# Linear attention on one Trainium2 core: the making of the first MLP's ternary weights starts in segment 0 instead of segment 1

## The chip, the cores and the metric

The kernel runs on one core of one Trainium2 chip. The metric is the device time of one execution in microseconds (us). Before the change it is 1266.23 us, the median of three runs (1266.03 to 1268.11).

## What is computed

The reference sends x of shape (4, 1024, 256) through four blocks, each added to its input and layer-normalised: decayed linear attention, an MLP with ternary weights, softmax attention, and a second MLP with ternary weights. The change touches the first two. Cut to what matters:

```python
# linear attention: q, k, v, u = split(x @ W_qkvu.T); q, k = silu(q), silu(k)
kv_new = block_decay * kv + einsum(k * k_decay, v)           # state, chunk after chunk
out    = einsum(q * q_decay, kv) + einsum(einsum(q, k) * diag_decay, v)
y      = (u * rms_norm(out)) @ W_out.T
# ternary weights of the first MLP, by groups of 64 of one row
w = w_fp32.astype(bfloat16)
scale = clip(mean(abs(w_g)), 1e-8, None)
q = clip(round(w_g / scale), -1, 1)
w_used = w + ((q * scale) - w)
```

## The kernel before

The 4096 rows of x are 32 tiles of 128 rows. Four tiles make a **segment** of 512 rows, so there are eight segments, 0 to 7, and a batch is two of them. The linear attention stage is written as one list of steps, made by `linear_steps` (L135 to L205). Each engine walks the whole list in order and does its own part of each step: `linear_pe` (TensorE), `linear_act` (ScalarE), `linear_dve` (VectorE), `linear_pool` (GpSimd) and `linear_sp` (SyncE, which issues all the transfers). An engine never overtakes its own earlier step. They meet through semaphores only.

A segment has 16 places, n = 0 to 15 (two halves of the heads, four chunks of 128 rows, two parities). At each place the list holds, in this order: a `score` step two places ahead (TensorE multiplies the stacks of q and k, L582; VectorE multiplies by the decay into `scored`, L736), one piece of work of the next segment or of the one before, the `weigh` step of this place (TensorE, L596 and L600, needs `scored`), and then, if there is one, a phase of the ternary weights.

The pieces of the next segment are its projections: `qk` for q or k (TensorE L552, ScalarE L656 with SiLU and L659 as bf16 high part, GpSimd L793 for the remainder `rest`), `qk_rest` (ScalarE L663 for the middle part, GpSimd L798 for the low part), `u` and `v`, and `state` (L572, with the carried state updated on VectorE L730 and on GpSimd L814 and L817). The pieces of the segment before are its outputs: `ln` and `root` (ScalarE L388 and L688, VectorE L393, L399, L756), then four `y` (TensorE L618, VectorE L764, L381, L383). Segment 0 has no outputs beside it and part of segment 1's projections are done ahead of it; segment 7 has no projections beside it.

The three parts of q and k are stored to memory (L851) and read back as stacks (L864) by the `fetch` steps, at n = 7 and n = 15, for the next segment. SyncE waits in a `fetch` until the stores have landed and until TensorE has finished with the old stack. Behind the first of the two it issues the load of xT for the segment after next.

**The ternary weights.** They are made in 12 chunks of 128 x 512, eight of `w_gate_up` (into `w_first`) and four of `w_proj` (into `w_second`). Each chunk has four phases, two places apart:

- ("wb", "mag"): ScalarE rounds the loaded chunk to bf16 (L430), waiting for its load and for the end of the chunk before; VectorE takes the magnitude (L445).
- ("sum"): TensorE sums by groups (L435) into one of three banks that it shares with the projections; VectorE scales (L448); SyncE issues the load of the next chunk (L425), waiting until the present one was rounded.
- ("gate"): VectorE, for the first eight chunks also with a running maximum (L452, L455), then L456.
- ("sign", "add"): VectorE L459, L462, L464; GpSimd L477 and L479.

The load of chunk 0 is issued at the very start of the kernel. After the 48 phases come `quant_end`, a reduction over the partitions on GpSimd (L484), and five phases later `quant_factors`, five tiny operations on VectorE (L489 to L497). At eight phases a segment, chunks 0 and 1 are made in segment 1, 2 and 3 in segment 2, and so on to 10 and 11 in segment 6; `quant_end` stands at n = 0 of segment 7 and `quant_factors` at its n = 10. The first MLP begins after the stage has ended (`linear_over`, L875).

Of the kernel before, what the change touches and what calls it, by code (L numbers as in the profile page):

```python
# [134 lines left out]
def linear_steps():  # L135

    steps, rest = [], []

    def projections(s):
        for blk in (0, KB, 1, KB + 1):  # L140
            yield [("qk", s, blk)]
        yield [("u", s, 0)]
        yield [("u", s, 1), ("decay_q", s)]
        for i in range(GRP):
            yield [("v", s, i)]
        yield [("state", s, i) for i in range(GRP) if (s * GRP + i) % TB != TB - 1]

    def outputs(s):
        yield [("ln", s - 1)] * (s > 0) + [("root", s)]
        for i in range(GRP):  # L150
            yield [("y", s, i)]

    def work(piece):
        left = rest[:]
        rest.clear()
        steps.extend(piece)
        rest.extend(("qk_rest", *step[1:]) for step in piece if step[0] == "qk")
        steps.extend(left)

    for n, piece in enumerate(projections(0)):  # L160
        work(piece)
        if n in (3, 4):
            steps.append(("fetch", 0, n - 3))
    ahead = list(projections(1))
    for piece in ahead[:2 * KB]:
        work(piece)
    quant = [[("quant", c, phase) for phase in phases] for c in range(12) for phases in (("wb", "mag"), ("sum",), ("gate",), ("sign", "add"))]
    quant += [[("quant_end",)], [], [], [], [], [("quant_factors",)]]
    steps.append(("main",))
    pending = []  # L170
    for s in range(SEGS):
        proj = (list(projections(s + 1)) if s else ahead[2 * KB:]) if s + 1 < SEGS else []
        outs = list(outputs(s - 1)) if s else []
        pieces = proj[:3] or [[], [], []]
        proj = proj[3:]
        for k in range(5):
            pieces += outs[k:k + 1] + proj[k:k + 1]
        pieces += proj[5:]
        pairs = [(half, c, par) for half in range(KB) for c in range(GRP) for par in range(2)]
        steps += [("score", s, *pairs[0]), ("score", s, *pairs[1])]  # L180
        for n, (half, c, par) in enumerate(pairs):
            if n + 2 < len(pairs):
                steps.append(("score", s, *pairs[n + 2]))
            work(pieces.pop(0) if pieces else [])
            steps.append(("weigh", s, half, c, par))
            if (c, par) == (0, 1):
                steps += pending
                pending = []
                if s and half == 0:
                    pending = [("meansq", s - 1)]  # L190
            elif n == 2:
                steps += pending
                pending = []
            if s and n % 2 == 0 and quant:
                steps += quant.pop(0)
            if (c, par) == (GRP - 1, 1):
                pending = [("gate", s, half)]
                if s + 1 < SEGS:
                    steps.append(("fetch", s + 1, half))
    steps += pending + [("meansq", SEGS - 1)]  # L200
    for piece in outputs(SEGS - 1):
        steps += piece
    for phases in quant:
        steps += phases
    return steps  # L205
# [15 lines left out]
def program(nc, x_d, xT_d, slope_rows_d, slope_heads_d, w_qkvu_d, w_out_d, w_gu_d, w_proj0_d,  # L221
            w_qkv_d, b_qk_d, b_v_d, w_o_d, b_o_d, w_fc_d, w_proj1_d, const_d, rows_d, out_d):
    with ExitStack() as whole:
# [276 lines left out]

        PART_OUT = 16 * PARTS
        lin_steps = linear_steps()
        lin = Order(lin_steps)
        lin_ring = linear_ring(lin_steps)
# [1510 lines left out]
```

## Time and profile before

| | us |
|---|---|
| median of three runs | 1266.23 |
| lowest and highest | 1266.03, 1268.11 |
| time of the profiled execution | 1266.71 |
| span of its trace | 1264.6 |
| TensorE busy in the span | 1178.1 (93%) |
| ScalarE, VectorE, GpSimd busy | 909.7, 710.6, 428.8 |
| linear attention stage: segment 0 begins at | 36.1 |
| the first MLP's first TensorE instruction | 314.9 |

All times of rows are microseconds from the start of the span of one profiled execution, unless marked ns. PE is TensorE, DVE VectorE, ACT ScalarE, POOL GpSimd, SPq the queue on which SyncE issues transfers. A row of a timeline merges neighbouring instructions of one kind (x8 is eight of them); what stands in square brackets is how long the engine had been idle before them and what released it. A TensorE instruction's end is modelled, so busy TensorE time is not TensorE at its peak. The granted clock is a share of the full one: 1.00 is 2.4 GHz, 0.50 is 1.2 GHz.

### The profile page before, as it was taken

Reading aid. Unit: us, or ns where it says so; the run is one execution under the profiler, and the core shown is the slowest. Engines: PE = TensorE matmul, PEld = TensorE weight load, DVE = VectorE, ACT = ScalarE, POOL = GpSimd, SP = SyncE. Lnnn points to the kernel's source line nnn. Section 1 sums busy time; section 2 is a strip of 40 time slices with the busy share of each in tenths; the row PEclk is TensorE's granted clock in tenths of the full one; section 3 lists DMA queues with packets and bytes.
Section 4 is the critical chain, followed back from the end, with each engine's and each line's share of the span. In section 5 each row is a group of like instructions: output and inputs, shape, how many; then the busy total and the mean of one; then the engine's idle time right before and its main releaser. Section 6 shows DMA issues by size and latency. Waiting matters only on the chain.

```text
span 1264.6 us, 21967 instructions
## 1 busy us (share of the span) xinstructions
PE 1178.1 (93%) x8248; PEld 553.1 (44%) x8248; DVE 710.6 (56%) x1421; ACT 909.7 (72%) x1318; POOL 428.8 (34%) x408
## 2 busy tenths in 40 slices
PE   7889999998998999999899999999999999989997
PEld 4445555555465666666311122222222222346665
DVE  3457778778688988788531222332222322376776
ACT  6244433341877776333499999999999999888894
POOL 4545555562443444455450000001000000055552
PEclk9989999999899999999899999999999999999999
DMA  7878798782100000132211011011011110000011
GB/s 217 171 147 197 161 188 174 156 182 40 50 1 1 1 1 2 37 117 100 69 26 43 26 35 34 26 34 34 26 34 37 34 34 8 1 1 18 34 35 50
DMA packets 51527, 81.61 MB, mean 65 GB/s; under 512 B 6988, under 2 KB 36428, under 8 KB 48332
## 3 DMA queue, kind: packets, MB, share of 16 engines
q1 hardware_dynamic: 51416, 80.15, 26.4%
q8 instruction: 67, 1.10, 0.4%
q14 instruction: 44, 0.36, 0.1%
HBM read 54.96 MB, written 25.17 MB: 63 GB/s over the span
## 4 chain that ended last, share of the span: by engine, by line
PE 46%; ACT 22%; issue 16%; DVE 7%; POOL 4%; DMA 3%; SPq 1%; ACTq 0%; DVEq 0%; POOLq 0%
ACT prob L1790 17%; PE psum L974 8%; PE psum L1465 4%; PE psum L1289 4%; PE psum L1258 4%; PE psum L994 4%; PE psum L1771 3%; PE psum L1760 2%; PE psum L1468 2%; PE psum L1732 2%; DMA parts_dram<-parts 2%; PE psum L552 2%; DVE x L399 1%; PE psum L558 1%; DVE scored L736 1%
## 5 line engine op out<-in xcount | busy, mean ns | idle before, releaser
L1790 ACT ACTIVATE prob<-psum 128x1024 f32<-128x1024 f32 x512 | 472.5, 1232 | 6.4 <-PE psum L1760 3.5
L1771 PE MATMUL psum<-prob,v_all 128*32 128x512 f32 x2048 | 274.2, 607 | 0.0
L1760 PE MATMUL psum<-q_stack,k_stack 51*128 51x512 f16 x1024 | 187.8, 389 | 25.3 <-issue 3.1
L1760 PEld LDWEIGHTS psum<-q_stack,k_stack 51*128 51x128 f16 x1024 | 45.1, 93 | 296.0 <-ACT prob L1790 279.1
L1806 DVE STREAM_TRANSPOSE turned<-psum 128x512 f32<-128x512 f32 x32 | 23.0, 717 | 236.9 <-PE psum L1771 236.9
L974 PE MATMUL psum<-xT,w_first 128*128 128x512 f16 x512 | 124.2, 389 | 8.4 <-ACT gate L1015 5.4
L1184 POOL TENSOR_TENSOR total<-total,square_h 128x512 f32<-128x512 f32 x56 | 82.3, 1469 | 112.8 <-ACT square_h L1035 110.6
L552 PE MATMUL psum<-xT,w_qkvu 128*128 128x512 f32 x192 | 95.3, 627 | 9.6 <-DMA w_qkvu<-in_w_qkvu 8.3
L477 POOL TENSOR_TENSOR tq_diff<-tq_mag,tq_raw 128x512 f32<-128x512 bf16 x8 | 9.3, 1164 | 279.5 <-DVE tq_mag L464 279.5
L1389 POOL TENSOR_TENSOR hidden<-gate 128x512 f32<-128x512 f32 x64 | 73.7, 1151 | 79.4 <-ACT gate L1310 73.2
L736 DVE TENSOR_TENSOR scored<-psum,decay 128x512 f32<-128x512 f32 x128 | 85.4, 682 | 24.0 <-PE psum L582 23.8
L974 PEld LDWEIGHTS psum<-xT,w_first 128*128 128x128 bf16 x512 | 50.7, 100 | 61.5 <-issue 9.6
L1771 PEld LDWEIGHTS psum<-prob,v_all 128*32 128x32 f32 x2048 | 40.8, 108 | 72.6 <-issue 71.4
L1739 DVE TENSOR_TENSOR x<-psum,x 128x256 f32<-128x256 f32 x32 | 13.6, 424 | 100.7 <-PE psum L1732 100.6
L1555 POOL TENSOR_TENSOR prob<-prob,const 128x512 f32<-128x512 f32 x32 | 52.5, 1641 | 46.8 <-DVE prob L1519 46.8
L1289 PE MATMUL psum<-w_second,hidden_parts 128*128 128x256 bf16 x512 | 66.1, 275 | 2.3 <-DVE hidden_parts L1356 2.1
L1258 PE MATMUL psum<-xT,w_first 128*128 128x512 f16 x256 | 66.1, 383 | 0.3 <-DVE xT L1348 0.3
L994 PE MATMUL psum<-w_second,hidden_parts 128*128 128x256 bf16 x512 | 64.7, 273 | 0.0
L1015 ACT ACTIVATE gate<-psum 128x512 f32<-128x512 f32 x64 | 38.1, 596 | 31.9 <-PE psum L974 31.3
L1289 PEld LDWEIGHTS psum<-w_second,hidden_parts 128*128 128x128 f16 x512 | 49.3, 100 | 26.1 <-issue 14.6
L1465 PE MATMUL psum<-prob 128*128 128x512 f32 x128 | 60.3, 593 | 0.3 <-ACT prob L1493 0.3
L1139 DVE SCALAR_TENSOR_TENSOR hidden<-gate,h_factor,psum 128x512 f32<-128x512 f32 x64 | 47.7, 746 | 21.4 <-PE psum L974 15.2
(183 smaller groups left out, 2000.0 us busy)
## 6 DMA issues: line engine op xcount, KB each, us to landing
parts_dram<-parts SPq DMA_DIRECT2D x96, 128.0 KB
parts_dram<-parts SPq DMA_DIRECT2D x32, 256.0 KB, 2.8
q_stack<-parts_dram SPq DMA_DIRECT2D x16, 384.0 KB, 6.1
k_stack<-parts_dram SPq DMA_DIRECT2D x16, 384.0 KB, 7.2
q_stack<-parts_dram SPq DMA_DIRECT2D x96, 64.0 KB, 2.1
k_stack<-parts_dram SPq DMA_DIRECT2D x96, 64.0 KB, 2.1
xT<-in_xT SPq DMA_DIRECT2D x8, 512.0 KB, 10.9
x<-in_x SPq DMA_DIRECT2D x4, 1024.0 KB, 13.8
```

The lines of the kernel that those rows point to most:

```text
L552: m = e.matmul(out, L.w_qkvu[:, k, col:col + P], L.xT[:, s % 2, k, :], start=k == 0, stop=k == KB - 1, skip_group_check=True)
L736: e.tensor_tensor(L.scored[:, n % 3, :].rearrange("p (h t) -> p h t", h=HU), bank[n % 3].rearrange("p (h t) -> p h t", h=HU), L.decay[:, a ...
L974: m = e.matmul(out, M.w_in[:, k, col:col + P], M.xT[:, g % 2, part, k, :], start=first, stop=last, skip_group_check=True)
L994: m = e.matmul(bank[5 + at % 2][:, 0:D], M.parts[:, g % SLOTS, part, hb, n * P:(n + 1) * P], w_proj[:, hb, :], start=first, stop=last, ski ...
L1184: e.tensor_tensor(M.total[:, g % 2, :], M.total[:, g % 2, :], M.square[:, b % HRING, :], ALU.add).then_inc(signals["mh_total"], 1)
L1258: m = e.matmul(bank[b % 3], M.w_in[:, k, hb * P:(hb + 1) * P], M.xT[:, g % 2, part, k, :], start=k == 0 and part == 0, stop=k == KB - 1 an ...
L1289: m = e.matmul(bank[5 + at % 2][:, 0:D], M.parts[:, g % SLOTS, part, hb, n * P:(n + 1) * P], w_proj[:, hb, :], start=hb == 0 and part == 0 ...
L1389: e.tensor_tensor(M.hidden[:, b % HRING, :], gate, gate, ALU.mult).then_inc(signals["re_h"], 1)
L1465: m = e.matmul(bank[p], R.xT[:, s, k, :], R.w_qkv[:, k, 0:QK], start=k == 0, stop=k == KB - 1, skip_group_check=True)
L1760: m = e.matmul(pairs[r][:, h * N:(h + 1) * N], A.k_stack[head_rows(h), s, pair, kb * P:(kb + 1) * P], A.q_stack[head_rows(h), s, pair, th ...
L1771: m = e.matmul(out_bank(n)[j * HP:(j + 1) * HP, :], v_all[:, b * TB + kb, unit * HU + j, :], A.prob[:, n % 3 * 2 + j // 2, j % 2 * N:(j % ...
L1790: e.activation(A.prob[:, buf, :], pairs[k % 3][:, :], ACT.Exp, scale=SCORE_SCALE).then_inc(signals["a_exp"], 1)
```

## The change

The condition that kept segment 0 free of ternary phases is dropped. The list of phases is the same and is started eight places sooner:

```diff
-            if s and n % 2 == 0 and quant:
+            if n % 2 == 0 and quant:
                 steps += quant.pop(0)
```

So chunks 0 and 1 are made in segment 0, 2 and 3 in segment 1, and so on to 10 and 11 in segment 5. Segment 6 makes none, but has `quant_end` at n = 0 and `quant_factors` at n = 10; segment 7 has none of it. The loads of chunk 1 and 2 are issued in segment 0, at n = 2 (ahead of the `fetch` steps of segment 1's stacks) and at n = 10 (between the two).

## Rows read from the trace of the kernel before

**Rows 1.** Busy time by engine in segments 0, 4 and 6

```profile
core 0: us, PE busy (x) PEld busy (x) DVE busy (x) ACT busy (x) POOL busy (x), PEclk, DMA share, GB/s
36.10:66.93 30.83, 21.87 (x249) 14.11 (x249) 13.99 (x24) 5.03 (x11) 11.63 (x13) 0.90 0.86 174
...
179.76:215.19 35.43, 33.96 (x303) 20.26 (x299) 28.50 (x59) 14.81 (x26) 19.76 (x20) 1.00 0.86 188
...
252.32:287.04 34.72, 33.96 (x302) 20.25 (x299) 27.45 (x56) 14.92 (x26) 20.37 (x20) 1.00 0.87 179
```

**Rows 2.** Timeline of TensorE, end of segment 0 and start of segment 1

```profile
57.36 0.64 PE L600 MATMUL psum<-scored,v_pad 128*32 128x128 f32 x16
66.93 1.46 PE L582 MATMUL psum<-q_stack,k_stack 96*128 96x128 bf16 x12 [8.92 <-DMA k_stack<-parts_dram]
69.66 3.75 PE L552 MATMUL psum<-xT,w_qkvu 128*128 128x512 f32 x4 [1.27 <-DMA xT<-in_xT]
...
74.67 1.94 PE L552 MATMUL psum<-xT,w_qkvu 128*128 128x512 f32 x4
```

**Rows 3.** Timeline of SyncE's transfer queue, segment 0

```profile
40.84 9.54 SPq L851 DMA_DIRECT2D parts_dram<-parts  x12
52.81 0.31 SPq L864 DMA_DIRECT2D q_stack<-parts_dram  x1
...
55.48 0.42 SPq L827 DMA_DIRECT2D xT<-in_xT  x1
```

**Rows 4.** Six stack transfers (L864) issued 52 to 56: time to landing

```profile
DMA to landing us min/median/max: 5.9/8.5/11.9
```

**Rows 5.** VectorE groups of the ternary phases in segment 6 (two chunks), busy and mean

```profile
L459 DVE SCALAR_TENSOR_TENSOR tq_below<-tq_scale,tq_wb 128x512 bf16<-128x512 bf16 x2 | 2.0, 984 | 0.0
...
L445 DVE SCALAR_TENSOR_TENSOR tq_mag<-tq_wb 128x512 bf16<-128x512 bf16 x2 | 1.8, 908 | 3.2 <-ACT tq_wb L430 3.2
...
L456 DVE SCALAR_TENSOR_TENSOR tq_gate<-tq_scale,tq_wb 128x512 bf16<-128x512 bf16 x2 | 1.4, 682 | 0.0
```

**Rows 6.** TensorE's granted clock (the value behind its busy time), two single microseconds

```profile
60.00:61.00 1.00, 0.00 (x0) 0.95 1.33 221
...
74.00:75.00 1.00, 1.00 (x13) 0.72 0.74 90
```

**Rows 7.** Timeline of GpSimd: segment 6, segment 7, first MLP

```profile
259.31 1.15 POOL L793 TENSOR_TENSOR rest<-kT,parts 128x512 f32<-128x512 f32 x1
...
299.31 0.38 POOL L484 PARTITION_ALL_REDUCE top_scale<-peak  x1 [5.67 <-issue]
...
389.87 1.07 POOL L1119 PARTITION_ALL_REDUCE qk_heads<-qk_heads  x1 [5.96 <-DVE qk_heads L1065]
398.21 4.08 POOL L1184 TENSOR_TENSOR total<-total,square_h 128x512 f32<-128x512 f32 x3 [7.26 <-ACT square_h L1035]
```

**Rows 8.** Line L1184 on GpSimd's sequencer: count, ns, first and last start

```profile
L1184 POOLq MODIFY_POOL_CONFIG  x4: 83/91/99, 299.6 to 390.9; - x4
```

**Rows 9.** Timeline of ScalarE around the second reduction

```profile
389.32 0.61 ACT L1035 ACTIVATE square_h<-hidden 128x512 f32<-128x512 f32 x1
```

**Rows 10.** Timeline of ScalarE, segment 6

```profile
261.61 0.61 ACT L663 ACTIVATE parts<-rest 128x512 bf16<-128x512 f32 x1
```

**Rows 11.** Timeline of VectorE, segment 6

```profile
266.43 0.69 DVE L736 TENSOR_TENSOR scored<-psum,decay 128x512 f32<-128x512 f32 x1
```

**Rows 12.** Timeline of TensorE, segment 6

```profile
268.72 0.43 PE L600 MATMUL psum<-scored,v_pad 128*32 128x128 f32 x8
...
277.41 0.39 PE L435 MATMUL psum<-tq_mag,group_ones 128*128 128x512 bf16 x1 [0.55 <-DVE x L764]
277.64 0.39 PE L582 MATMUL psum<-q_stack,k_stack 96*128 96x128 bf16 x4
```

**Rows 13.** Timeline of TensorE, segment 7

```profile
290.58 0.49 PE L596 MATMUL psum<-qT,kv_next 128*128 128x128 f32 x2 [0.87 <-POOL kv_next L817]
...
305.39 0.42 PE L600 MATMUL psum<-scored,v_pad 128*32 128x128 f32 x8 [0.57 <-DVE scored L736]
```

## The prediction

> **What bounds the kernel now.** First the busy time by segment. In segments 4 and 6 TensorE is busy 33.96 of 35.43 and of 34.72 us [rows 1]: a segment with two chunks has only 1.5 and 0.8 us in which TensorE stands, so little can be won by taking the ternary work out of it. Both have the same pieces; segment 4 is 0.7 us longer, and its chunks have the running maximum. In segment 0 TensorE is busy 21.87 of 30.83 us and VectorE 13.99 [rows 1]. The reason is in the timeline of TensorE: its last instruction there ends at 58.0, it stands until the stack of segment 1 lands at 66.9, and then once more until xT lands at 69.66 [rows 2]. The transfers come one behind the other: SyncE issues twelve stores from 40.84 on, the stacks from 52.81 on (it waited for stores to land), and xT at 55.48 [rows 3]. So VectorE's idle time of segment 0 is real, and the queue of transfers decides when segment 1 begins.
>
> Last I look at what GpSimd does around its two reductions, because the change moves one of them from a place where GpSimd has nothing behind it to one where it has.
>
> **Segment 0.** It gets eight phases of two chunks. VectorE: of the rows of its phases the longest take 0.98 and 0.91 us, the third 0.68 [rows 5]; with five others at no more than 0.68 and the tiny maximum at 0.2 (an estimate from these rows) a chunk is at most 5.5 us, two are 11 us. That fits into the time between 58.0 and 69.66 [rows 2] if it can start in time. Chunk 0 was loaded at the kernel's start, so its phases run. Chunk 1's load is a new one there; it goes out at about 50.4, behind the last store (40.84 + 9.54) and ahead of the stacks [rows 3]. The first stack transfer, 384 KB issued at 52.81, takes 5.9 us to land [rows 4], so the stores ahead are through at 56 to 57; 256 KB take 1.3 us, half of what the 512 KB of xT took after the last stack (66.93 to about 69.6) [rows 2]. Chunk 1 lands at about 58. ScalarE and VectorE wait for it in order, and the last seven places of segment 0 stand behind it: another five or six `scored`, a gate and three phases, some 10 us of VectorE. They end near 68. TensorE needs them only after xT, so this is hidden; its cover is the wait for xT, and if chunk 1 landed later than 62 the rest would be paid one for one. Chunk 1's 256 KB delay the stacks and xT by 1.3 us: **+1.3**. The load of chunk 2 stands behind xT and ahead of stacks that are needed at segment 1's middle; I take it at nothing, covered by these eight places; 1.3 us if they were late.
>
> TensorE's clock: it stood from 58.0, the granted clock was still 0.95 in the microsecond from 60 and came back to the full level within 74 to 75 [rows 6], 7 to 8 us after TensorE had begun again at 66.93. The four matmuls at 69.66 took 3.75 us; at the full level they take 1.94 [rows 2]. With the change TensorE stops near 56 and begins again at 59 to 60, with the rest of segment 0, 11 us before xT lands. By the 7 to 8 us of the rows the full level is back in time: **-1.8**. The bounds are 0 and -1.8, for that work is broken; I take the second, since its distance is longer than the one seen.
>
> **Segments 1 to 5.** The same phases as before with chunks two further on. Only segment 4 changes, it loses the running maximum: **-0.7** (segment 4 against 6 [rows 1]).
>
> **Segment 6, the reduction.** At n = 0, GpSimd has just made the first `rest` and would begin the second at 259.31 [rows 7]. Now the reduction comes between. It took 0.38 us, behind 5.67 us in which GpSimd waited for nothing that the trace shows, in segment 7 [rows 7]. Behind it nothing waited. But the other reduction, in the first MLP, has work behind it: it ends at 390.94, and the next addition begins at 398.21 [rows 7], though a square that it only had to add was ready since 389.93 [rows 9]; three additions then follow each other. The sequencer shows a change of GpSimd's configuration charged to that addition's line, at 299.6 and at 390.9 [rows 8], right after each reduction. I read this as code that has to be brought back, 7.27 us. The trace of before doesn't show it with a subtraction behind it; the bounds are 0 (the profile itself blames the square) and 7.3; I take 7.3, as the square of 389.93 excludes the profile's reading. The block is 5.67 + 0.38 + 7.27 = 13.3 us.
>
> The Trainium skill (GPSIMD Engine Reference, Instruction dispatch) says that the first call of a freshly loaded kernel costs about 6 us more, with no instruction in the profile. The 5.67 us agree. With the page's figure both ways the block would be 12.3 us and the sum below 1 us smaller, an estimate by that page.
>
> Who waits: ScalarE's L663, at 261.61 before [rows 10], needs that second `rest`; it moves to about 273.8, by 12.2 us. Behind it on ScalarE stand `ln` and `root`, behind these on VectorE the normalising and then the `scored` of place 6, at 266.43 before [rows 11], and behind that TensorE's `weigh` at 268.72 [rows 12]. With 12 us more and 0.69 us of its own that `scored` ends at 279.1: TensorE stands from about 268 and is **10.4** us late at place 6. Meanwhile q's stores for segment 7 are late by as much as TensorE, so their loads keep their distance. Standing 10.8 us, TensorE loses its full clock again, as it did within 3 us in segment 0 [rows 2, 6]. In the 4.6 us (full work from 69.66) to 7.4 us until it is back half of the work is lost: **+2.6**, bounds 0 and 3.7. In the rest of the segment the ternary phases are missing: TensorE had 0.55 us of idle time, the sum's own 0.23 (277.41 to 277.64) and some 0.2 of smaller gaps [rows 12]: **-1.0**. Segment 6 is +12.0.
>
> **Segment 7.** GpSimd no longer adds chunk 11 before the state's update, for which TensorE stood 0.87 us; the five tiny operations no longer delay a `scored`, 0.57 us [rows 13]. I take **-1.2**, between 0 and -1.5, as the stacks' second half may be next to limit.
>
> **Sum.** 1.3 - 1.8 - 0.7 + 12.0 - 1.2 = +9.6. Against the profiled execution's 1266.7 that is 1276.3; the median is 0.5 below it, so **1275.8**. The MLP behind starts when this stage has ended and has the same work, so nothing gives it back.
>
> **Rivals.**
>
> *The way back is free* (chance 0.10). The 7.27 us belong to the square, as the profile puts it. Then the block is 6.05 us, `scored` 6 is late by 4.9 and TensorE by 3.3, without a lasting low clock: -0.5 - 0.7 + 3.3 - 1.0 - 1.2 = -0.1, **1266.1**. For it speaks the releaser in brackets; against it the square at 389.32 [rows 9].
>
> *The reduction is hidden* (0.05), the other side. GpSimd's configuration would be changed while it still works, both ways, and the reduction cost its own 0.38 us. For it: the reduction at 389.87 is put down to VectorE, not to itself [rows 7]. Then -0.5 - 0.7 - 1.5 (all of segment 6's ternary gaps) - 1.2 = -3.9, **1262.3**. It decides from the point where the block is shorter than TensorE's slack, 13.3 - 10.4 = 2.9 us at most with what lies between.
>
> *Chunk 1 lands late* (0.07). Behind twelve stores the load may be slow. If it lands at 65 instead of 62, the second half of segment 0 is 3 us late on top of the forecast: **1279**. Rows 3 speak for a full queue, rows 4 for one that is through by 57.
>
> **Chances.** Forecast 0.76, from 1270 to 1281: down by the low clock (2.6) and a way back of 5.7 instead of 7.3 (1.6); up by 1.8 for segment 1's clock, 1.1 for segment 6's, and 2 for segments 4 and 7 giving nothing. The first rival makes most of "no change". The remaining 0.02 lie above 1281. A measurement of this kernel tells 0.2% (2.5 us) from no change. Faster by more 0.05, within 0.10, slower by more 0.85. The range 1270 to 1281 leaves out the first two rivals and the tail.
>
> **What would show it.** In the profile after: the reduction at about 265 in segment 6, and the next GpSimd operation not before 271; TensorE idle for about 10 us at place 6, the releaser `scored`; a granted clock near 0.5 for some microseconds behind it; chunk 1's rounding near 58; xT's matmul at 70.9 with 1.94 us. It is wrong if GpSimd goes on directly behind the reduction, or if TensorE's gap at place 6 is below 4 us.

## The result, and the profile after

The changed kernel takes **1275.2 us** (median of 4 runs, 1274.3 to 1276.2) against 1266.1 (4 runs beside it, 1265.6 to 1268.1): a ratio of 1.0069, 95% interval 1.0052 to 1.0086. It is slower, as forecast, 0.6 us below the predicted 1275.8. The profiled execution took 1275.89 with a span of 1273.9 us, 9.3 more than before.

First the busy time by segment after the change, bounded as in [rows 1] by TensorE's first scores: segments 0, 1, 4 and 6.

```profile
core 0: us, PE busy (x) PEld busy (x) DVE busy (x) ACT busy (x) POOL busy (x), PEclk, DMA share, GB/s
37.73:70.04 32.31, 24.05 (x251) 14.99 (x251) 22.87 (x41) 6.03 (x12) 15.30 (x16) 0.88 0.88 181
70.04:108.77 38.73, 36.95 (x307) 22.73 (x307) 28.05 (x56) 14.60 (x25) 17.22 (x16) 0.92 0.82 168
182.29:216.98 34.69, 33.96 (x302) 20.25 (x299) 27.44 (x56) 14.89 (x26) 20.36 (x20) 1.00 0.85 187
253.68:299.71 46.03, 34.79 (x301) 20.77 (x297) 22.31 (x50) 13.94 (x24) 18.23 (x20) 0.89 0.60 127
```

VectorE's busy time of segment 0 went from 14.0 to 22.9 us, so the phases really run there. Segment 4 fell from 35.43 to 34.69, and segment 6 rose from 34.72 to 46.03: TensorE is busy there for only 0.8 us more, the rest is standing. In all, in us from one first score to the next (the last to the first MLP's first matmul, L974), and against the prediction's terms:

| segment | before | after | difference | predicted |
|---|---|---|---|---|
| 0 | 30.8 | 32.3 | +1.5 | +1.3 |
| 1 | 39.3 | 38.7 | -0.6 | -1.8 |
| 2, 3 | 73.5 | 73.5 | 0.0 | 0 |
| 4 | 35.4 | 34.7 | -0.7 | -0.7 |
| 5 | 37.1 | 36.7 | -0.4 | 0 |
| 6 | 34.7 | 46.0 | +11.3 | +12.0 |
| 7 | 30.7 | 29.2 | -1.5 | -1.2 |

That is +9.6. Two things lie outside: segment 0 began 1.6 us later (37.73 instead of 36.11), most of it for a load at the kernel's start whose code did not change (TensorE's first L552 waited for `w_qkvu` until 9.66 instead of 8.31), and the first MLP gave 1.9 back: its first matmul is 11.2 us later than before, the last of its second matmuls (L994, 509.6 before, 518.9 after) only 9.3.

Segment 6 now, engine by engine. GpSimd's timeline after the change shows three neighbours; in brackets stand the idle time ahead of an operation and what ended it.

```profile
259.28 1.15 POOL L793 TENSOR_TENSOR rest<-qT,parts 128x512 f32<-128x512 f32 x1
266.03 0.38 POOL L484 PARTITION_ALL_REDUCE top_scale<-peak  x1 [5.59 <-DMA parts_dram<-parts]
273.42 1.14 POOL L793 TENSOR_TENSOR rest<-kT,parts 128x512 f32<-128x512 f32 x1 [7.01 <-issue]
```

The reader is to see the second bracket: behind the reduction GpSimd waits 7.01 us for nothing that the profile knows, and then makes the `rest` that began at 259.31 before [rows 7]. The block is 5.59 + 0.38 + 7.01 = 13.0 us. (The "DMA" of the first bracket had nothing to tell a reduction of `peak`; e7 has this idle time too, 5.88 us, with "issue" as its releaser.) ScalarE's timeline shows who waits:

```profile
274.60 0.63 ACT L663 ACTIVATE parts<-rest 128x512 bf16<-128x512 f32 x1 [11.80 <-POOL rest L793]
275.25 1.28 ACT L388 ACT_TABLE_LOAD   x1
276.54 0.30 ACT L388 ACTIVATE std<-mv,ln_eps 128x4 f32<-128x4 f32 x1
```

L663 moved from 261.61 [rows 10] to 274.60. Behind it VectorE's timeline:

```profile
276.87 0.18 DVE L393 RECIPROCAL rstd<-std 128x4 f32<-128x4 f32 x1 [13.16 <-ACT std L388]
277.08 2.95 DVE L399 TENSOR_SCALAR x<-x,mv,rstd 128x256 f32<-128x256 f32 x4
...
280.16 1.29 DVE L736 TENSOR_TENSOR scored<-psum,decay 128x512 f32<-128x512 f32 x2
```

And last TensorE's timeline, which stops at 269.7 and goes on when the first of those two `scored` is there:

```profile
269.28 0.39 PE L596 MATMUL psum<-qT,kv_next 128*128 128x128 f32 x2
280.91 0.65 PE L600 MATMUL psum<-scored,v_pad 128*32 128x128 f32 x8 [11.24 <-DVE scored L736]
...
281.89 2.02 PE L618 MATMUL psum<-w_out,uT 128*128 128x256 f32 x4
```

The `weigh` of place 6 stands 27.2 us behind its segment's start instead of 16.4: 10.8 us late. L618 takes 2.02 us behind the gap and 1.08 later in the segment: TensorE is at 1.2 GHz instead of 2.4. The stretches of the same trace (the value behind GpSimd's busy time is the granted clock) give the length of that:

```profile
271.00:273.00 2.00, 0.00 (x0) 0.00 (x0) 0.00 (x0) 0.00 (x0) 0.00 (x0) 1.00 0.00 0
273.00:275.00 2.00, 0.00 (x0) 0.00 (x0) 0.00 (x0) 0.40 (x1) 1.58 (x2) 0.75 0.00 0
...
281.00:283.00 2.00, 2.00 (x15) 1.44 (x16) 1.93 (x5) 1.11 (x2) 1.26 (x2) 0.50 0.49 153
...
284.00:285.00 1.00, 1.00 (x13) 0.53 (x10) 0.93 (x3) 0.00 (x0) 1.00 (x2) 0.87 0.35 93
285.00:286.00 1.00, 1.00 (x4) 0.38 (x2) 0.70 (x2) 0.00 (x0) 1.00 (x2) 1.00 1.04 290
```

The full clock is back 3 to 4 us after TensorE's return, not after 7 to 8 as at the start of segment 1 before [rows 2, 6].

At the other end, segment 0 and 1. SyncE's queue after the change has the new load (L425) where the prediction put it, behind the stores and ahead of the stacks:

```profile
41.62 10.36 SPq L851 DMA_DIRECT2D parts_dram<-parts  x12
52.02 0.56 SPq L425 DMA_DIRECT2D tq_raw<-in_w_gu  x1
54.41 0.31 SPq L864 DMA_DIRECT2D q_stack<-parts_dram  x1
...
57.68 0.42 SPq L827 DMA_DIRECT2D xT<-in_xT  x1
```

Chunk 1 is rounded by ScalarE as soon as it is there:

```profile
60.78 0.63 ACT L430 ACTIVATE tq_wb<-tq_raw 128x512 bf16<-128x512 f32 x1 [9.83 <-DMA tq_raw<-in_w_gu]
```

TensorE's timeline around it:

```profile
57.13 0.42 PE L600 MATMUL psum<-scored,v_pad 128*32 128x128 f32 x8
62.28 0.59 PE L435 MATMUL psum<-tq_mag,group_ones 128*128 128x512 bf16 x1 [4.73 <-DVE tq_mag L445]
...
67.77 0.43 PE L600 MATMUL psum<-scored,v_pad 128*32 128x128 f32 x8 [0.63 <-DVE scored L736]
70.04 1.46 PE L582 MATMUL psum<-q_stack,k_stack 96*128 96x128 bf16 x12 [1.84 <-DMA k_stack<-parts_dram]
73.02 3.45 PE L552 MATMUL psum<-xT,w_qkvu 128*128 128x512 f32 x4 [1.52 <-DMA xT<-in_xT]
```

One idle time of 8.9 us before [rows 2] became 4.7, 0.6 and 1.8. The matmul behind xT still takes 3.45 us; at the full clock it takes 1.94. The stretches say why: the full clock came back (66 to 68), but work ended at 68.2, and it was gone again at 70:

```profile
60.00:62.00 2.00, 0.00 (x0) 0.00 (x0) 0.56 (x1) 1.11 (x2) 0.00 (x0) 0.50 0.97 197
...
66.00:68.00 2.00, 1.37 (x27) 0.70 (x26) 1.97 (x5) 0.00 (x0) 0.00 (x0) 1.00 1.09 138
...
70.00:72.00 2.00, 1.46 (x12) 1.20 (x12) 1.32 (x3) 0.00 (x0) 1.61 (x2) 0.50 1.07 173
```

### The profile page after: what moved, and what is told of

Read it like the earlier page. It is cut to its first block, busy times and chain, and to the rows that moved or that the text cites. A ratio compares the mean times of both kernels' runs of the same rounds, so it can differ in the third digit from the quotient of the medians.

```text
span 1273.9 us, 21967 instructions
## 1 busy us (share of the span) xinstructions
PE 1179.9 (93%) x8248; PEld 554.4 (44%) x8248; DVE 711.2 (56%) x1421; ACT 909.1 (71%) x1318; POOL 428.5 (34%) x408
## 3 DMA queue, kind: packets, MB, share of 16 engines
q8 instruction: 66, 1.08, 0.4%
## 4 chain that ended last, share of the span: by engine, by line
PE 46%; ACT 21%; issue 17%; DVE 7%; POOL 4%; DMA 4%; SPq 1%; ACTq 0%; DVEq 0%; POOLq 0%
ACT prob L1790 17%; PE psum L974 8%; PE psum L1465 4%; PE psum L1289 4%; PE psum L994 4%; PE psum L1258 4%; PE psum L1771 3%; PE psum L1760 2%; PE psum L1468 2%; DMA parts_dram<-parts 2%; PE psum L1732 2%; PE psum L552 2%; PE psum L558 1%; DVE x L399 1%; PE psum L600 1%
## 5 line engine op out<-in xcount | busy, mean ns | idle before, releaser
L974 PE MATMUL psum<-xT,w_first 128*128 128x512 f16 x512 | 121.6, 383 | 8.8 <-ACT gate L1015 4.9
L1184 POOL TENSOR_TENSOR total<-total,square_h 128x512 f32<-128x512 f32 x56 | 82.3, 1470 | 119.4 <-ACT square_h L1035 110.2
L552 PE MATMUL psum<-xT,w_qkvu 128*128 128x512 f32 x192 | 95.1, 626 | 11.2 <-DMA w_qkvu<-in_w_qkvu 9.7
L974 PEld LDWEIGHTS psum<-xT,w_first 128*128 128x128 bf16 x512 | 49.9, 98 | 60.4 <-issue 5.5
L600 PE MATMUL psum<-scored,v_pad 128*32 128x128 f32 x1024 | 55.3, 289 | 13.5 <-DVE scored L736 13.4
L1258 PE MATMUL psum<-xT,w_first 128*128 128x512 f16 x256 | 65.7, 381 | 0.3 <-DVE xT L1348 0.3
L994 PE MATMUL psum<-w_second,hidden_parts 128*128 128x256 bf16 x512 | 64.7, 272 | 0.0
L1289 PEld LDWEIGHTS psum<-w_second,hidden_parts 128*128 128x128 f16 x512 | 48.8, 99 | 24.2 <-issue 12.8
## 6 DMA issues: line engine op xcount, KB each, us to landing
xT<-in_xT SPq DMA_DIRECT2D x8, 512.0 KB, 10.4
```

The lines of the kernel that those rows point to most:

```text
L552: m = e.matmul(out, L.w_qkvu[:, k, col:col + P], L.xT[:, s % 2, k, :], start=k == 0, stop=k == KB - 1, skip_group_check=True)
L974: m = e.matmul(out, M.w_in[:, k, col:col + P], M.xT[:, g % 2, part, k, :], start=first, stop=last, skip_group_check=True)
L994: m = e.matmul(bank[5 + at % 2][:, 0:D], M.parts[:, g % SLOTS, part, hb, n * P:(n + 1) * P], w_proj[:, hb, :], start=first, stop=last, ski ...
L1184: e.tensor_tensor(M.total[:, g % 2, :], M.total[:, g % 2, :], M.square[:, b % HRING, :], ALU.add).then_inc(signals["mh_total"], 1)
L1258: m = e.matmul(bank[b % 3], M.w_in[:, k, hb * P:(hb + 1) * P], M.xT[:, g % 2, part, k, :], start=k == 0 and part == 0, stop=k == KB - 1 an ...
L1289: m = e.matmul(bank[5 + at % 2][:, 0:D], M.parts[:, g % SLOTS, part, hb, n * P:(n + 1) * P], w_proj[:, hb, :], start=hb == 0 and part == 0 ...
```

## The experiments

Two theories stood at first. **Theory**: the 9 us are the reduction's two ways on GpSimd, in and back, in front of a `rest` that the critical path needs; without it the change gains. **Rival**: part of it comes from segment 0 (the earlier load, SyncE's queue). Later two more questions came: where else the reduction could stand, and why it cost more there. "Before" is the kernel before on the same chip, 1266.2 to 1266.8 in all groups with rounds.

| run | what it is | us (median, range, runs) | ratio to before, 95% |
|---|---|---|---|
| e1 | change, reduction in segment 7 | 1262.6 (1262.3 to 1264.6, 6) | 0.9970 [0.9958, 0.9982] |
| e10 | e1 again | 1262.8 (1262.1 to 1265.3, 8) | 0.9974 [0.9964, 0.9985] |
| e3 | change, a copy for the reduction | 1262.7 (1261.3 to 1264.8, 5) | 0.9966 [0.9952, 0.9980] |
| e2 | before, one more reduction in segment 6 | 1281.7 (1278.6 to 1282.6, 4) | 1.0112 [1.0096, 1.0128] |
| e7 | change, two reductions in a row | 1276.6 (1276.2 to 1277.2, 4) | 1.0079 [1.0064, 1.0095] |
| e4 | e1, two buffers for the raw chunks | 1263.7 (1261.1 to 1266.0, 11) | 0.9982 [0.9972, 0.9991] |
| e5 | change from place 8 of segment 0 on | 1264.1 (1260.5 to 1265.2, 11) | 0.9981 [0.9972, 0.9990] |
| e6 | change, reduction at place 8 of segment 6 | 1268.3 (1265.1 to 1270.9, 11) | 1.0012 [1.0003, 1.0021] |
| e8 | before, two idle loads in segment 0 | 1267.4 (1265.5 to 1268.9, 11) | 1.0007 [0.9998, 1.0016] |
| e9, e11, e12 | loads or fetch moved around the reduction | 1287.7, 1282.7, 1266.8 (one each) | not timed |

**e1: the reduction put back where it was.** The chunks run eight places sooner as in the change, the end of the list is padded.

```diff
-    quant += [[("quant_end",)], [], [], [], [], [("quant_factors",)]]
+    quant += [[]] * 8 + [[("quant_end",)], [], [], [], [], [("quant_factors",)]]
```

> The changed kernel with the reduction and the factors put back to where they stood, n = 0 and n = 10 of segment 7; the ternary phases still begin in segment 0. My theory: segment 6 loses the stall of 11.2 us and the 1.5 us of low clock behind it, its 46.0 us become 33.2 to 33.4, and segment 7 gets the 0.6 us of the factors back: 1275.2 - 12.7 + 0.6 = 1263.1, about 3 us below the kernel before. The rival, that the early start itself costs (the new load in front of segment 1's stacks, the late second half of segment 0), expects 1271 to 1275.

It took 1262.6 us, 12.6 below the changed kernel and below the kernel before. GpSimd's timeline of e1 has the same idle time ahead of the reduction and nothing behind that needs GpSimd:

```profile
294.10 0.38 POOL L484 PARTITION_ALL_REDUCE top_scale<-peak  x1 [5.60 <-issue]
```

Segment 6 is 33.20 us long instead of 34.72 before: the ternary phases left it and took 1.5 us of gaps along. It is segment 6 of the changed kernel without the reduction and the five tiny operations, and with them it takes 46.03 us: the reduction costs some 12.8 us there. e10, the same kernel, confirms the time:

> The kernel of e1 once more with more rounds, as its interval was wide. Theory: 1262.6, 0.997 of before, with an interval that stays below 0.999. Rival (its lead over e4 and e5 was scatter): about 0.9982, as those two.

**e3: the reduction away, its place kept.** GpSimd copies `peak` in its stead; the first MLP's scale is then not reduced over the partitions.

```diff
-            pool.e.partition_all_reduce(top_scale[:, :], peak[:, :], P, REDUCE_MAX).then_inc(signals["tq_all"], 1)
+            if layer == 0:
+                pool.e.tensor_copy(top_scale[:, :], peak[:, :]).then_inc(signals["tq_all"], 1)
+            else:
+                pool.e.partition_all_reduce(top_scale[:, :], peak[:, :], P, REDUCE_MAX).then_inc(signals["tq_all"], 1)
```

> The changed kernel in which the first MLP's reduction over the partitions is left out: GpSimd copies the column of peaks in its place, at the same n = 0 of segment 6 (so the scales of that MLP go by each partition's own peak). My theory: an ordinary operation needs no change of code, so the stall is gone: 1275.2 - 12.7 = 1262.5. The rival, that any operation of GpSimd at this place holds the chain, expects 1272 or more.

GpSimd's timeline of e3: an ordinary operation in that place costs its own 0.19 us and no way.

```profile
260.56 0.19 POOL L485 COPY top_scale<-peak 128x1 f32<-128x1 f32 x1
260.71 1.16 POOL L796 TENSOR_TENSOR rest<-kT,parts 128x512 f32<-128x512 f32 x1
```

The time is that of e1, so what the change loses it loses by the reduction alone.

**e2: the kernel before with a reduction of one more column in segment 6.** Nothing of segment 0 is changed; the reduction in segment 7 stays.

```diff
                 steps += quant.pop(0)
+            if (s, n) == (6, 0):
+                steps.append(("probe",))
...
+                elif kind == "probe":
+                    pool.e.partition_all_reduce(probe[:, :], ln_eps[:, :], P, REDUCE_MAX)
```

> The kernel before, its ternary phases untouched, with a second reduction over the partitions (of a constant column into a spare one) on GpSimd at n = 0 of segment 6. My theory: a block of 13.0 us on GpSimd (5.6 us, 0.38 us, 7.0 us until the next ordinary operation), TensorE stands about 11 us at place 6, and the time is 1266.1 + 12.4 = 1278.5 or somewhat more, as chunk 10 is behind it. The rival, that only the first reduction of a kernel or only one with these data is dear, expects the second one, in segment 7, to be cheap and the sum to stay near 1266 + 12; the rival that the way back is free expects 1266.1 + 4 = 1270.

GpSimd's timeline of e2 has the block of the changed kernel, and the later reduction pays its way in once more:

```profile
268.12 0.38 POOL L826 PARTITION_ALL_REDUCE probe<-ln_eps  x1 [5.73 <-DMA parts_dram<-parts]
275.44 1.14 POOL L796 TENSOR_TENSOR rest<-kT,parts 128x512 f32<-128x512 f32 x1 [6.94 <-issue]
...
315.48 0.38 POOL L487 PARTITION_ALL_REDUCE top_scale<-peak  x1 [5.90 <-issue]
```

It is 14.8 us slower than before: 1281.7, where 1278.5 "or somewhat more" was expected, as chunk 10 stands behind the block. The trace does not put the 3 us there: segment 6 is 47.60 us long (255.39 to 302.99), 12.9 more than before, hardly more than the 12.8 of the changed kernel against e1. In that execution segment 0 began 2.1 us later than before and was 1.2 us longer, with unchanged code. The main point holds: the block alone, without the change, costs more than the whole loss.

**e7: two reductions in a row.** If the cost belongs to the reduction, two cost twice; if it belongs to the way, the second is nearly free.

```diff
                 elif kind == "quant_end":
                     quant_end_pool(pool, 0)
+                    pool.e.partition_all_reduce(probe[:, :], ln_eps[:, :], P, REDUCE_MAX)
```

> The changed kernel with a second reduction (of a constant column) directly behind the one in segment 6. If the price is one of changing GpSimd's code, as I think, it is paid once for both: the second takes 0.4 to 1.1 us and the time is 1275.2 + 0.4 to 1.1 = 1276. If every reduction pays its 5.6 us before and 7 us behind, the stall grows by 6 to 13 us, to 1281 to 1288.

GpSimd's timeline of e7:

```profile
264.42 0.38 POOL L485 PARTITION_ALL_REDUCE top_scale<-peak  x1 [5.88 <-issue]
264.71 0.42 POOL L823 PARTITION_ALL_REDUCE probe<-ln_eps  x1
272.22 1.14 POOL L794 TENSOR_TENSOR rest<-kT,parts 128x512 f32<-128x512 f32 x1 [7.08 <-issue]
```

The second costs 0.42 us. The price is one for a visit, 5.88 us in and 7.08 back here, not one for each reduction. What the ways consist of, the traces do not show. The sequencer's changes of configuration stand at the start of both (L484 at 260.4 and L793 at 266.4 after the change, like L1184 in [rows 8]); but in the whole way back of the changed kernel no transfer was under way (DMA share 0.00). That code is exchanged there, as the prediction and the expectations say, stays a reading. The Trainium skill (GPSIMD Engine Reference, Instruction dispatch) has about 6 us for the first call of a freshly loaded kernel; the ways in of these traces agree (5.59, 5.60, 5.73, 5.88), also where the same call had been made 47 us earlier (5.90 in e2).

**e4 and e5: is more to be had from segment 0?** e4 is e1 with two buffers, so that chunk 1 is loaded at the kernel's start and its phases need not wait for the queue; every later chunk is loaded one earlier. e5 starts the phases at place 8 of segment 0 only. Both keep the reduction in segment 7.

```diff
-            t.raw = sb("tq_raw", [P, 1 if in_bf16 else 2, N], F32)
+            t.raw = sb("tq_raw", [P, 2, N], F32)
...
             quant_sp(sp, 0, L.tq, 0)
+            quant_sp(sp, 0, L.tq, 1)
...
-                        quant_sp(sp, 0, L.tq, c + 1)
+                        quant_sp(sp, 0, L.tq, c + 2)
```

```diff
-            if n % 2 == 0 and quant:
+            if (s or n >= 8) and n % 2 == 0 and quant:
```

> The kernel of e1 with a second buffer for loaded chunks: chunks 0 and 1 are both loaded at the kernel's start, every later one a chunk sooner. No load of chunk 1 stands in front of segment 1's stacks, and segment 0's second half need not wait for it. If the 256 KB in front of the stacks cost what I took (1.3 us), the time is 1262.6 - 1.3 = 1261.3; TensorE's gap of 4 to 5 us at place 10 of segment 0 goes, but the wait for the stacks takes it over. The rival, that the start of segment 1 hangs on the sum of all bytes moved before it, wherever they stand, expects no change from e1: 1262.6.

> The changed kernel with the ternary phases begun at n = 8 of segment 0 and the reduction at n = 0 of segment 7. Chunk 1's load then stands behind the stacks of the first half and behind xT. Segment 6 has one chunk (half of the 1.2 to 1.5 us that a segment without chunks saves), segment 4 one chunk with the running maximum. My theory: 1262.6 - 1.3 (no load in front) + 0.6 + 0.3 = 1262.2, the same as e1 within what can be told. If the early load costs nothing, 1263.5.

e4 could not tell what its expectation asks: it moved the load of chunk 1 away, but by its last edit the load of chunk 2, of the same 256 KB, stands in its place. SyncE's queue of e4:

```profile
50.41 0.48 SPq L425 DMA_DIRECT2D tq_raw<-in_w_gu  x1
52.86 0.31 SPq L865 DMA_DIRECT2D q_stack<-parts_dram  x1
```

It took 1263.7 where 1261.3 was expected. e5 has no load there and took 1264.1, closer to the 1263.5 that was expected if the early load costs nothing than to 1262.2. Neither beats e1 (intervals overlap). In both TensorE's matmul behind xT takes 3.75 us as before: nothing that was tried with segment 0 got the clock back in time. So in segment 0 there is neither a loss nor a gain that these runs can tell.

**e8: the kernel before with two loads of 256 KB more in segment 0**, to price the +1.3 of the prediction by itself.

```diff
+            if s == 0 and n in (2, 10):
+                steps.append(("load_more", n))
```

> The kernel before with nothing changed but two more loads of 256 KB into a spare buffer on SyncE's queue in segment 0, at n = 2 (in front of segment 1's stacks) and at n = 10 (behind xT), where the changed kernel has its loads of chunks 1 and 2. It prices the loads alone. My theory: xT lands 1.3 us later and the kernel takes 1266.8 + 1.3 = 1268.1. If these loads fit into gaps of the transfers: no change, 1266.8.

+0.9 us with an interval of -0.3 to +2.0: inconclusive. The distance from segment 0's first score to the matmul behind xT says no more: 33.6 before, 35.3 with the change, but 35.3 in e2, whose segment 0 is that of before, and 33.8 to 36.4 in the rest. The eleven traces with a load ahead of the stacks have 34.9 on average, the three without (before, e2, e5) 34.2. Executions scatter by more than the term.

**e6: the reduction at place 8 of segment 6**, behind the last `rest`; only the state's update needs GpSimd next.

```diff
-    quant += [[("quant_end",)], [], [], [], [], [("quant_factors",)]]
+    quant += [[]] * 4 + [[("quant_end",)], [], [], [], [], [("quant_factors",)]]
```

> The changed kernel with the reduction at n = 8 of segment 6, where GpSimd has only one small operation before the states at n = 15: in e1's trace it is done at 272.8 and next waits for VectorE until 284.65. The block of 13.0 us then ends about 1.2 us after that point, so my theory expects 0 to 1.2 us more than e1: 1262.6 to 1263.8. If the reduction's price were one of its own and not one of what is queued behind it (for instance VectorE or the memory slowed meanwhile), it would be near the changed kernel: 1270 or more.

A miss by 4.5 us. GpSimd's timeline of e6: the ways took 7.89 and 10.39 us, the block 18.7 instead of 13.0, and TensorE stood 4.5 us for the state's update.

```profile
281.85 0.38 POOL L484 PARTITION_ALL_REDUCE top_scale<-peak  x1 [7.89 <-issue]
292.61 0.60 POOL L814 TENSOR_TENSOR kv_next<-kv_first,chunk_decay 128x256 f32<-128x256 f32 x1 [10.39 <-issue]
```

The stretches of e6 show the other engines meanwhile. Behind the clock stand the DMA engines' busy share and GB/s: the stacks for segment 7 keep them full, and VectorE works too.

```profile
273.90:281.80 7.90, 7.90 (x85) 5.59 (x82) 6.11 (x13) 1.83 (x4) 0.06 (x1) 1.00 1.03 184
282.30:292.60 10.30, 7.26 (x87) 5.14 (x85) 6.06 (x12) 2.94 (x5) 0.00 (x0) 0.93 0.89 154
```

**e9, e11 and e12** ask which of the two it is. e9 and e11 are the changed kernel with loads of 256 KB that nobody needs, in e9 eight at place 2 of segment 6, in e11 sixteen ahead of place 0. e12 is e6 with the fetch of segment 7's first stacks moved behind place 15. Of each there is one trace.

```diff
+                elif kind == "load_more":
+                    for k in range(16):
+                        if k >= 2:
+                            sp.wait_ge(f"more_in{k % 2}", 16 * (k // 2))
+                        e.dma_start(L.more[:, k % 2], w_gu_d[:, k // 4 * N:(k // 4 + 1) * N]).then_inc(signals[f"more_in{k % 2}"], 16)
```

```diff
-                    steps.append(("fetch", s + 1, half))
+                    steps += [("fetch", s + 1, h) for h in ((half,) if s != 6 else (0, 1) if half else ())]
```

> Theory (bringing GpSimd's code in and back takes longer while transfers keep the DMA engines busy): the changed kernel with eight extra loads of 256 KB of a weight, two in flight at a time, issued at place 2 of segment 6. Without them the stretch behind the reduction (266.4 to 273.4) had no transfer in it and took 7.0 us. With them it takes 9 to 10.5 us as in e6, the whole is 2 to 3.5 us slower than the changed kernel, 1278 to 1279. Rival (the longer stretches of e6 come from the place, not from the transfers): 7.0 us again, and a time of 1275 to 1276.5, the loads being needed by nobody.

> In e9 the extra loads stood in SyncE's queue behind stores that waited for GpSimd, so none was under way in the stretch. Here the changed kernel has sixteen of them, two in flight, ahead of place 0 of segment 6: 1.36 us each by e9 (10.87 us for eight), so they last some 22 us from about 252 on, over the stretch ahead of the reduction (5.6 us without them) and most of the one behind it (7.0, 7.8 in e9). Theory (transfers that keep the DMA engines busy lengthen both): about 8 and 10 us, the reduction to the next subtraction at least 9.0. Rival (e6's longer stretches come from the place): 5.6 to 5.9 and 7.0 to 7.8. The time of the whole tells nothing here, since segment 7's stores wait behind the loads: some 1280 to 1300.

> e11 kept 5.79 and 6.89 us with loads under way through most of both stretches (DMA share 0.60 of the first), so loads of 256 KB as such do not lengthen them. Here the reduction stands at place 8 as in e6, and the fetch of the first half of segment 7's stacks (in e6 issued at 272.2 and 281.9, inside the two stretches) stands behind place 15. Theory (the stacks' transfers lengthened the stretches of e6): 5.6 to 5.9 and 6.9 to 7.8 us. Rival (the place does, that is what the other engines do there, VectorE above all, which worked through both stretches of e6): 7.5 to 8.5 and 9.5 to 11 again. The whole is slower than e6, segment 7 having to wait for its stacks: 1272 to 1282.

e9 told nothing of this: its loads stood in SyncE's queue behind stores that waited for GpSimd, and were issued at 280.5, after the block. Its way back was 7.75 us with no transfer under way. (Its 1287.7 us lie far above what either theory expected, and e12's 1266.8 below.) In e11 they were under way; its stretches ahead of and behind the reduction, and GpSimd's timeline:

```profile
259.60:265.40 5.80, 5.80 (x64) 3.23 (x63) 2.09 (x4) 2.23 (x4) 0.04 (x1) 1.00 0.62 199
265.90:272.60 6.70, 2.97 (x20) 1.40 (x18) 0.00 (x0) 0.00 (x0) 0.00 (x0) 0.92 0.61 179
```

```profile
265.43 0.38 POOL L487 PARTITION_ALL_REDUCE top_scale<-peak  x1 [5.79 <-issue]
272.69 1.14 POOL L796 TENSOR_TENSOR rest<-kT,parts 128x512 f32<-128x512 f32 x1 [6.89 <-issue]
```

5.79 and 6.89: transfers with a share of 0.6 lengthen nothing. e12 was no test: SyncE has nothing between the two places in segment 6, so it issued the fetch at 272.8 all the same (272.2 in e6), and the ways were long again, 7.52 and 8.50 us.

Ways of several runs side by side, by DMA share and by VectorE's busy share of the stretch:

| way | DMA share | VectorE | us |
|---|---|---|---|
| in, before (segment 7) | 0.01 | 0.97 | 5.67 |
| in, e1 (segment 7) | 0.27 | 0.98 | 5.60 |
| in, after | 0.63 | 0.37 | 5.59 |
| in, e2 (segment 6) | 0.78 | 0.47 | 5.73 |
| in, e9 (first MLP) | 0.00 | 0.99 | 6.25 |
| in, e12 | 1.05 | 0.82 | 7.52 |
| in, e6 | 1.03 | 0.77 | 7.89 |
| back, before (first MLP) | 0.02 | 0.94 | 7.26 |
| back, after | 0.00 | 0.00 | 7.01 |
| back, e11 | 0.61 | 0.00 | 6.89 |
| back, e9 | 0.00 | 0.00 | 7.75 |
| back, e12 | 0.92 | 0.67 | 8.50 |
| back, e6 | 0.89 | 0.59 | 10.39 |

VectorE alone is out: it was busier in the short ways of before and e1. The rate does not tell them apart either: the long ways had 154 to 188 GB/s, e2's short one 218. What is left is that only ways with a DMA share of 0.89 or more were longer than 6.3 us in or 7.8 back, and all four of them were. They are the ways of one place in two kernels, so whether the busy DMA engines do it or something else of that place stays open; no run had them full elsewhere.

## Why the prediction was right, point by point

**Right by its mechanism.** The reduction at place 0 costs a way in and a way back, 5.59 + 0.38 + 7.01 = 13.0 us against 13.3, the way back is real and not the square's (which settles the first rival: in e7 and e2 it has "issue" as its releaser, and no square near), it reaches TensorE through L663, the normalising and the `scored` of place 6, and TensorE is late by 10.8 us there against 10.4. e1 and e3 take it away and with it 12.5 us; e2 puts it alone into the kernel before and loses more than the change does. "Code that has to be brought back" is the prediction's name for the way back; its length is shown, its nature is not. The reduction is not hidden, so the second rival is out; it would need a place where nothing is wanted from GpSimd for 13 us, and e1 is such a place. Chunk 1 landed at 60.8 and not at 58, but ahead of 62, so the third rival did not come either.

**The step that failed** is the -1.8 for TensorE's clock at the start of segment 1. It counted from TensorE's new start, as if the engine then worked until xT landed. It began at 62.3, reached the full clock at 66, ran out of work at 68.2, and had the low one again at 70.0. The matmul behind xT took 3.45 us and not 1.94; the segment won 0.6 us. In e1, e4, e5 and e10 it took 3.75, the time of before, with the clock at 0.50 from 66 to 74; e1's segment 1 won 0.5 us all the same (38.8 us long), so hardly anything of the 0.6 is the clock's. A gap that is split is not a gap that is gone.

**Mis-sized terms.** The low clock behind the stall of segment 6 was put at +2.6, from 4.6 to 7.4 us of half work. TensorE worked at 0.50 for 3 to 4 us. From place 6 to the next segment's start it is 18.3 us before and 18.8 after. e1 separates the two terms, for it has neither phases nor a reduction in segment 6. TensorE's timeline of e1:

```profile
268.00 0.43 PE L600 MATMUL psum<-scored,v_pad 128*32 128x128 f32 x8
...
285.29 0.84 PE L582 MATMUL psum<-q_stack,k_stack 96*128 96x128 bf16 x12
```

That is 17.3 us: the missing phases gave the 1.0 of the prediction, and the low clock cost 1.5 and not 2.6. Segment 5 gave 0.4 where nothing was expected (0.5 in e1); why stays open. "Nothing gives it back" was not so: 1.9 us came back in the first MLP. In the trace of before the first 32 matmuls of L974 take 10.01 us with a low clock until nearly 324; after the change the clock had fallen earlier, already in the stretch of 325 to 327, and was full again at about 332, 3 us after the first matmul instead of 6. TensorE's timeline after the change:

```profile
325.57 1.94 PE L959 MATMUL psum<-const,x 128*128 128x128 f32 x8 [2.71 <-issue]
328.93 7.31 PE L974 MATMUL psum<-xT,w_first 128*128 128x512 f16 x26 [1.41 <-DVE xT L1130]
```

26 matmuls in 7.31 us are 32 in some 8.6 (the further ones at 0.22): 1.4 of the 1.9. **The +1.3** for chunk 1's load in front of the stacks was met by +1.5, but e8, e5 and the scatter of equal segments 0 do not let me call it shown. The sum of the terms, +9.6, equals the measured +9.6 of the stage because these errors cancel (-0.7 in segment 6, -0.4, -0.3, +1.2, +0.2), and +1.6 of scatter at the start met -1.9 in the MLP. The direction and the size of the block were foreseen; that the total is only 0.6 us off is luck.

**Segment 7** behaved as said: GpSimd no longer adds chunk 11, and the 0.87 us of TensorE's waiting for `kv_next` [rows 13] are gone; of its waits for `scored` one of 0.43 is left. It won 1.5, the upper end given. Nearly all of it comes from chunk 11: in e1, where the reduction and the five tiny operations are still in segment 7, the segment takes 29.4 us, only 0.2 more. What the change wins in segments 4 to 7 is what e1 keeps: some 3.5 us against before (ratios 0.9970 and 0.9974).

## What to carry to other kernels

Moving all steps of a list forward moves its last one too, and that one can be of another kind: here the chunks' phases are worth some -3.5 us and one instruction of 0.38 us costs 12.6. Before moving an instruction of a special kind, look in the trace for what its engine did ahead of it and behind it, and at another place where work is queued behind it; the idle time there, named "issue" or blamed on a finished neighbour, is its price. Put such calls next to each other, or where the engine is not needed for the length of both ways, and leave a margin: the same 13 us were 16 to 19 at another place.

A clock that comes back after a gap pays only if work follows without another gap. And an experiment that moves a transfer in a queue must be looked at in that queue first: two of mine moved nothing, and e4 put a load in the place of the one that it took away.

## What the runs showed of the hardware

- On GpSimd a visit to the reduction costs 5.6 to 6.3 us in (5.59 after the change, 6.25 in e9's first MLP) and 6.9 to 7.8 us back to an ordinary operation (6.88 in e5's first MLP, 7.75 in e9), once for two in a row (e7), and again for the same call 47 us later (e2).
- With the DMA engines full (shares of 0.89 to 1.05) the ways took 7.5 to 7.9 and 8.5 to 10.4 us; at 0.78 (e2) and below nothing of it was seen. The cause is not separated.
- TensorE's granted clock stayed at 1.00 for 4 us into the gap of segment 6 (idle from 269.7, 0.75 in the stretch from 273 to 275) and came back 3 to 4 us after the return at 280.9; at the start of segment 1 before, the return took 7 to 8 us with gaps in the work between [rows 2, 6].
